# First matmuls on 512 tokens and second matmuls in passes of 16 blocks, in a transformer layer on eight cores

## The chip, the cores and the metric

The kernel runs on all 8 cores of one Trainium2 chip. Each core takes two of the 16 sequences (4096 tokens) and needs nothing from the others. The time is that of the slowest core, in microseconds (us) on the device.

## The reference

One layer on x of 16 x 2048 x 1024 in float32, with attention of one head (128 wide, causal) and a feed-forward part beside it, both on the same normalized input:

```python
xn = _layernorm(x, axis=-1)
Q, K, V = xn @ Wq, xn @ Wk, xn @ Wv
logits = einsum('bqd,bkd->bqk', Q, K) * 128 ** -0.5        # causal mask, softmax
attn_out = (softmax(logits) @ V) @ Wo
hidden = xn @ W1 + b1                                       # 1024 -> 4096
imag = w_imag * sin(theta + hidden * 0.1)
phase = cos(theta) * w_real + sin(theta) * w_imag
act = relu(hidden + phase * imag * 0.1)
x = x + attn_out + act @ W2 + b2                            # 4096 -> 1024
```

## The kernel before, in words

**Work.** A core's 4096 tokens are 16 groups g of 256 (GT), each of two tiles of 128 tokens. Everything is multiplied in bf16. The 4096 hidden features are 32 blocks c of 128. The first matmuls of a unit (g, c), F1, are 8 matmuls of 256 columns (line 532) into one of two psW banks. ACT then takes the sine of the bank (line 540, into one of two ss), DVE combines it with the bank (line 554, into one of two u2) and applies bias and relu (line 573, into one of 12 rb). The second matmuls of a unit, F2, are 4 matmuls of 512 columns (line 624) that add into four psO banks, two token tiles by two halves of the 1024 outputs. A run of units that adds into psO without a break is a pass. When it ends, DVE adds the four banks into X (line 582, evict), and the last pass of a group is stored (line 592).

**Order.** PE, DVE, ACT, POOL and SP each carry out one list in order, and the lists are written out by a planner. Time is counted in slots: slot u issues F1 of unit u, then what `plan` holds for the slot, then the F2 of the units that lag behind by LAG = 5 (9 in the first 62 slots, fewer in stretches). Groups 0 and 1 share their weights as these arrive: the first 64 units go through both, block by block, and their F2 is cut into five passes each (blocks 0-5, 6-11, 12-17, 18-24, 25-31). From group 2 on a group is one pass of 32 blocks.

**Weights.** W1 and W2 come in 26 pieces each (20 of one block, 6 of two), cast from float32 to bf16 on the way; a block is 0.262 MB in bf16. POOL issues them all in one list (lines 203 and 210), with Wqkv and Wo between, 54 DMAs. POOL also computes the roots of the layer norm (line 299) and issues the b2 adds.

**Residual and b2.** X has five buffers of 128 tokens. x is loaded a second time for the residual, a DMA on POOL's queue adds b2 to it (line 749), and the evictions add psO. For groups 0 and 1 the X of the norm stays as residual: b2 is added after the fourth pass, and evict waits for that (`t_res`) in the last pass alone:

```python
dve.after(done, t_res[g][tt] if final else None)
```

**Layer norm.** DVE takes mean and variance of a tile (lines 290 to 296), POOL the root, DVE normalizes (line 306). Tiles 0 to 7 are transposed on PE (line 317) and copied to xn by ACT or DVE; later ones by a DMA on SP's queue (line 339). Tile 4 is loaded at slot 16, its statistics are in slot 21, and the first F1 waits for tiles 0 and 1.

**Attention.** Per group Q and K (line 350), V (line 370); per tile of 128 queries the logits (line 400) go to lg (float32), DVE finds the maximum, ACT loads the exp table, takes exp into pr and loads the sine's table again (lines 436 to 441), DVE scales pr (line 446), a DMA on SP's queue transposes it to pT (line 459; by PE for the first six tiles), PE multiplies by V (line 483), and Wo is added into psO (line 603). lg and pT are separate buffers.

**At the start** PE runs 140 matmuls of 128 columns on a tile of ones (line 223) until tile 0 is there.

Of the kernel before, what the change touches and what calls it, by code (L numbers as in the profile page):

```python
# [10 lines left out]
BF16 = mybir.dt.bfloat16  # L11
# [13 lines left out]
GT = 256  # L25
NG = NTOK // GT
GPS = T // GT
QSCALE = float(DK) ** -0.5
LNEPS = 1e-5
LAG = 5  # L30
NRB = 12
XBAR = 4
WARM = 140
VMASK = 6
RELU_ACT = 16
HEAD = 4
NWIDE = 8
# [55 lines left out]
def build_nc():  # L93
    nc = bass.Bass("TRN2", target_bir_lowering=False)
# [16 lines left out]
    with ExitStack() as ctx:  # L111
# [20 lines left out]
        mask_sb = sbuf("mask_sb", [128, 128], BF16)  # L132
        X = [sbuf(f"X{i}", [128, D]) for i in range(5)]
        xn_tm = sbuf("xn_tm", [128, D], BF16)
        xn = [sbuf(f"xn{i}", [128, NCD * GT], BF16) for i in range(3)]
# [5 lines left out]
        pT = sbuf("pT", [128, T], BF16)  # L141
        diag = sbuf("diag", [128, 128], BF16)
        o_fm = [sbuf(f"o_fm{i}", [128, GT], BF16) for i in range(2)]
        rb = [sbuf(f"rb{i}", [128, GT], BF16) for i in range(NRB)]
        ss = [sbuf(f"ss{i}", [128, GT], BF16) for i in range(2)]
        u2 = [sbuf(f"u2{i}", [128, GT]) for i in range(2)]
        bn = [sbuf(f"bn{i}", [128, 12]) for i in range(2)]
        mv = [sbuf(f"mv{i}", [128, 2]) for i in range(2)]
        rs = [sbuf(f"rs{i}", [128, 2]) for i in range(2)]
        mx = sbuf("mx", [128, 8])  # L150
        sm = [sbuf(f"sm{i}", [128, 2]) for i in range(2)]
# [14 lines left out]
        l_b2 = [land(f"l_b2_{i}") for i in range(5)]  # L166
# [8 lines left out]
        l_o = [[land(f"l_o{i}{h}") for h in range(2)] for i in range(5)]  # L175


        t_x = {}

        def load_x(tile, buf, *free):  # L180
            sp.after(*free)
            t_x[tile] = l_x[buf].start(sp, lambda e: e.dma_start(
                X[buf][:], x_in[tile * 128:(tile + 1) * 128, :]))

        t_const = l_const.start(sp, lambda e: e.dma_start(fp_sb[:], fpar))
        t_idn = l_idn.start(act, lambda e: e.dma_start(idn_sb[:], idn))

        t_half = {}
        for tile in range(4):
            t_half[tile] = l_h[tile].start(sp, lambda e, tile=tile: e.dma_start(  # L190
                X[tile][:, 0:512], x_in[tile * 128:(tile + 1) * 128, 0:512]))
            t_x[tile] = l_x[tile].start(act, lambda e, tile=tile: e.dma_start(
                X[tile][:, 512:D], x_in[tile * 128:(tile + 1) * 128, 512:D]))
        t_mask = l_mask.start(sp, lambda e: e.dma_start(mask_sb[:], maskd))
# [22 lines left out]

        t_ones = dve.mark(lambda e: e.memset(diag[:], 1.0))
# [11 lines left out]

# [4 lines left out]
        tmp = [lg[:, i * NCF:(i + 1) * NCF] for i in range(6)]  # L235
        act.do(lambda e: e.preload_act_table_set("trig_and_small"))
        def angles():
# [43 lines left out]
        xn_buf = [g % 3 for g in range(NG)]  # L281
        t_tm_free = {}
        f1_done = {}
        ln_ix = [0]

        def ln_stats(tile, buf):
            i = ln_ix[0] % 2
            ln_ix[0] += 1
            dve.after(t_half.get(tile, t_x[tile]))
            dve.do(lambda e: e.bn_stats(bn[i][:, 0:6], X[buf][:, 0:512]))  # L290
            dve.after(t_x[tile])
            t = dve.mark(lambda e: e.bn_stats(bn[i][:, 6:12], X[buf][:, 512:1024]))  # L292
            dve.after(t)
            t = dve.mark(lambda e: e.bn_aggr(mv[i][:], bn[i][:]))
            dve.after(t)
            t = dve.mark(lambda e: e.tensor_scalar(  # L296
                rs[i][:, 0:1], mv[i][:, 1:2], LNEPS, None, ALU.add))
            pool.after(t, t_const)
            t = pool.mark(lambda e: e.tensor_tensor(  # L299
# [641 lines left out]
```

How the kernel before makes its waits and increments, by code:

```python
    def after(self, *tokens):  # L57
        for tok in tokens:
            if tok is None:
                continue
            sem, value = tok
            if self.passed.get(sem.name, 0) >= value:
                continue
            self.passed[sem.name] = value
            self.items.append(lambda e, sem=sem, value=value: e.wait_ge(sem, value))
# [4 lines left out]
    def mark(self, fn):  # L70
        self.count += 1
        self.items.append(lambda e: fn(e).then_inc(self.sem, 1))
        return (self.sem, self.count)
# [13 lines left out]
    def start(self, queue, fn):  # L87
        self.n += 16
        queue.do(lambda e: fn(e).then_inc(self.sem, 16))
        return (self.sem, self.n)
```

## Time and profile before

| what | value |
|---|---|
| timed runs | 1017.62, 1202.02, 1210.2 us; median 1202.02 |
| profiled execution's own time | 1015.5 us |
| its span, slowest core | 1014.0 us (1012.6 to 1014.0 over the cores) |
| granted TensorE clock of its cores | 0.999 to 1.000 |
| busy: PE, DVE, ACT, POOL | 996.4, 614.6, 395.5, 77.0 us |

The span runs from a core's first instruction to its last; the execution's own time has the ends around it as well. A busy PE is not a PE at its peak, since matmuls overlap: what a matmul costs is read from the distance between starts, not from the mean duration of one. Idle time of an engine that is not the bound costs nothing.

### The profile page before, as it was taken

The numbers are of one execution on the slowest core, as the hardware profiler recorded it, in microseconds if no ns is written. First come the engines' busy times: TensorE is split into PE (matmuls) and PEld (weight loads), VectorE is DVE, ScalarE is ACT, GpSimd is POOL, SyncE is SP. The second block draws the span as 40 slices with busy tenths as digits, with TensorE's granted clock in tenths as the row PEclk, the third lists the DMA queues.
The fourth block names the chain that finished last, engine by engine and source line by source line (L and its number), as shares of the span: only waits on it lengthen the run. The fifth ranks groups of instructions, "written<-read, shape, count | busy, mean of one in ns | idle before, by whom it ended". The sixth has DMA issues, their size and how long they took to land.

```text
span 1014.0 us, 21143 instructions; the slowest of 8 cores (1012.6 to 1014.0 us)
## 1 busy us (share of the span) xinstructions
PE 996.4 (98%) x7341; PEld 685.1 (68%) x7341; DVE 614.6 (61%) x1585; ACT 395.5 (39%) x740; POOL 77.0 (8%) x122
## 2 busy tenths in 40 slices
PE   7899999999999999999999999999999999999998
PEld 7566567676666766667676666766667676676665
DVE  5666766656666666665655565666566656655544
ACT  2355433434444344442433444334443434444321
POOL 5700000100000000000000001000000100000000
PEclk9999999999999999999999999999999999999999
DMA  9999952533325342353422324342452633414421
GB/s 173 176 180 175 180 122 65 124 84 75 76 77 116 89 112 51 87 116 88 117 70 74 68 70 115 82 103 65 91 99 64 128 88 74 90 43 103 103 44 43
DMA packets 89657, 98.86 MB, mean 97 GB/s; under 512 B 62032, under 2 KB 62160, under 8 KB 89552
## 3 DMA queue, kind: packets, MB, share of 16 engines
q1 hardware_dynamic: 76448, 61.82, 23.6%
q0 software_dynamic: 12384, 34.61, 21.0%
q10 hardware_dynamic: 720, 1.08, 0.4%
q8 instruction: 60, 0.98, 0.4%
q14 instruction: 45, 0.37, 0.1%
HBM read 84.02 MB, written 16.78 MB: 99 GB/s over the span
## 4 chain that ended last, share of the span: by engine, by line
PE 90%; DMA 4%; DVE 2%; POOL 1%; issue 1%; ACT 0%; DVEq 0%; ACTq 0%; POOLq 0%
PE psW L532 41%; PE psO L624 41%; DMA W_sb<-w 3%; PE psA L350 3%; PE psA L483 1%; PE psA L400 1%; PE psA L370 1%; DVE X L582 1%; PE psO L603 1%; DMA X<-x 1%; POOL W_sb L203 1%; POOL W_sb L210 1%; DVE u L554 0%; POOL rs L299 0%; DVE bn L292 0%
## 5 line engine op out<-in xcount | busy, mean ns | idle before, releaser
L532 PE MATMUL psW<-xn,W_sb 128*128 128x256 bf16 x4048 | 517.0, 273 | 6.3 <-DVE u L554 5.0
L624 PE MATMUL psO<-W_sb,rb 128*128 128x512 bf16 x2048 | 505.2, 379 | 3.1 <-DMA W_sb<-w 2.4
L532 PEld LDWEIGHTS psW<-xn,W_sb 128*128 128x128 bf16 x4048 | 393.2, 98 | 137.0 <-issue 9.8
L540 ACT ACTIVATE ss<-psW,ph_sb 128x256 bf16<-128x256 f32 x506 | 236.7, 474 | 563.9 <-PE psW L532 366.2
L554 DVE SCALAR_TENSOR_TENSOR u<-ss,Rp_sb,psW 128x256 f32<-128x256 bf16 x506 | 242.4, 479 | 290.8 <-ACT ss L540 289.7
L624 PEld LDWEIGHTS psO<-W_sb,rb 128*128 128x128 bf16 x2048 | 199.4, 98 | 171.8 <-issue 5.9
L573 DVE TENSOR_SCALAR rb<-u,fp_sb 128x256 bf16<-128x256 f32 x506 | 177.8, 351 | 46.6 <-DVE u L554 22.2
L299 POOL TENSOR_TENSOR rs<-rs,fp_sb 128x1 f32<-128x1 f32 x32 | 19.2, 599 | 566.7 <-DVE rs L296 446.3
L582 DVE TENSOR_TENSOR X<-psO,X 128x512 f32<-128x512 f32 x96 | 59.9, 682 | 3.6 <-PE psO L624 3.5
L749 POOL DMA_DIRECT2D X<-b2rep x32 | 28.6, 893 | 314.6 <-DMA X<-x 300.1
L414 DVE TENSOR_SCALAR_CACHE_REDUCE lg<-psA 128x512 f32<-128x512 f32 (+2 forms) x74 | 43.9, 593 | 0.0
L436 ACT ACT_TABLE_LOAD x32 | 41.1, 1283 | 0.6
L441 ACT ACT_TABLE_LOAD x32 | 41.1, 1283 | 0.6
L438 ACT ACTIVATE pr<-lg,mx 128x128 bf16<-128x128 f32 (+15 forms) x32 | 38.5, 1202 | 0.4
L350 PE MATMUL psA<-xn,Wqkv_sb 128*128 128x256 bf16 x256 | 30.6, 273 | 0.0
L400 PE MATMUL psA<-K_fm,Q_fm 128*128 128x512 bf16 (+2 forms) x80 | 27.8, 347 | 0.0
L350 PEld LDWEIGHTS psA<-xn,Wqkv_sb 128*128 128x128 bf16 x256 | 25.0, 98 | 2.9
L306 DVE TENSOR_SCALAR xn_tm<-X,mv,rs 128x1024 bf16<-128x1024 f32 x29 | 23.4, 808 | 0.3
L290 DVE BATCH_NORM_STATS2 bn<-X 128x6 f32<-128x512 f32 x32 | 22.0, 687 | 1.4 <-DMA X<-x 1.4
L443 DVE RECIPROCAL sm<-sm 128x1 f32<-128x1 f32 x32 | 5.2, 164 | 27.4 <-ACT pr L438 27.3
L292 DVE BATCH_NORM_STATS2 bn<-X 128x6 f32<-128x512 f32 x32 | 21.6, 675 | 0.0
L483 PE MATMUL psA<-pT,V_tm 128*128 128x128 bf16 x272 | 20.4, 219 | 0.0
(66 smaller groups left out, 274.7 us busy)
## 6 DMA issues: line engine op xcount, KB each, us to landing
X<-x SPq DMA_DIRECT2D x56, 512.0 KB, 5.7
X<-b2rep POOLq DMA_DIRECT2D x32, 512.0 KB, 5.7
out<-X SPq DMA_DIRECT2D x64, 256.0 KB, 3.9
W_sb<-w POOLq DMA_DIRECT2D x40, 256.0 KB, 28.1
W_sb<-w POOLq DMA_DIRECT2D x12, 512.0 KB, 70.5
X<-x ACTq DMA_DIRECT2D x4, 256.0 KB, 9.0
X<-x SPq DMA_DIRECT2D x4, 256.0 KB, 8.2
Wqkv_sb<-wqkv POOLq DMA_DIRECT2D x1, 768.0 KB, 23.3
```

The lines of the kernel that those rows point to most:

```text
L350: fn = lambda e, k=k, col=col, w=w: e.matmul(psA[b][:, col:col + GT], w[:, k * DK:(k + 1) * DK], xg[:, k * GT:(k + 1) * GT], start=(k == 0 ...
L400: fn = lambda e: e.matmul(psA[b][:, 0:w], Q_fm[:, half * 128:(half + 1) * 128], K_fm[:, si * 512:si * 512 + w], start=True, stop=not on_pe ...
L414: t = dve.mark(lambda e: e.tensor_scalar(lg[:, si * 512:si * 512 + seen], psA[b][:, 0:seen], 1.0, None, ALU.mult, ALU.max, accum_out=mx[:, ...
L436: act.do(lambda e: e.preload_act_table_set("exp_and_others"))
L438: state["exp"] = t_exp[J] = act.mark(lambda e: e.activation(pr[:, 0:n], lg[:, 0:n], AF.Exp, bias=mx[:, 5:6], accum_out=sm[J % 2][:, 0:1]))
L441: act.do(lambda e: e.preload_act_table_set("trig_and_small"))
L532: fn = lambda e, k=k: e.matmul(bank[:, 0:GT], w1_block(c, k), xg[:, k * GT:(k + 1) * GT], start=(k == 0), stop=(k == NCD - 1), skip_group_ ...
L540: t_sin[u] = act.mark(lambda e: e.activation(sines, bank[:, 0:GT], AF.Sin, scale=0.1, bias=ph_sb[:, c:c + 1]))
L554: t_stt[u] = dve.mark(lambda e: e.scalar_tensor_tensor(u2[u % 2][:], sines, Rp_sb[:, c:c + 1], bank[:, 0:GT], ALU.mult, ALU.add))
L573: t_relu[u] = dve.mark(lambda e: e.tensor_scalar(rb_of[u][:], u2[u % 2][:], b1c[:, c:c + 1], 0.0, ALU.add, ALU.max))
L582: partial[g, i] = bank_out[i] = dve.mark(lambda e: e.tensor_tensor(xt[:, h * 512:(h + 1) * 512], psO[i][:], xt[:, h * 512:(h + 1) * 512], ...
L624: fn = lambda e, i=i, tt=tt, h=h, u=u, c=c: e.matmul(psO[i][:], rb_of[u][:, tt * 128:(tt + 1) * 128], W2_sb[:, c * D + h * 512:c * D + (h ...
```

## The change

- A unit is now a block of 128 features on 512 tokens (S, c): one matmul of 512 columns in place of two of 256, with one ss and one u2 for all units. The first four blocks are done in two halves of 256 columns, since tiles 2 and 3 come later. Q and K of 512 tokens are 8 matmuls of 512 columns each.
- F2 still works on half groups h of 256 tokens, in passes of 16 blocks, half 0 and half 1 in turn; for the first 512 tokens the passes are blocks 0-7, 8-15, 16-31. F2 lags behind F1 by 10 slots; a slot has one F1 and, usually, two turns (a turn is the 4 matmuls of one half of one block). The last three blocks of a pass are one turn. The relu writes into two rings, 11 places for half 0 and 19 for half 1.
- `evict` waits for `t_res` wherever it exists. For the first 512 tokens b2 is added in slots 18 and 19 (half 0) and 22 and 23 (half 1).
- xn has two buffers of 512 tokens. Later tiles of the norm all pass through X4; the residual has X0 to X3. Tile 4 is loaded at once, its statistics are in slot 7 and its norm in slot 8.
- pT lies in the upper half of lg, so the logits of a tile wait until the weighted V of the tile before is done. All tiles from 4 on use the DMA transpose.
- Tiles 0 and 2 are normalized on ACT (scale and shift), tiles 1 and 3 on DVE. The weights are issued in the order of a computed due time, all before the slots begin.
- The scratch for POOL's DMA descriptors is set to 8192.

```diff
 NCF = DFF // 128
-GT = 256
-NG = NTOK // GT
-GPS = T // GT
+GT = 512
+NS = NTOK // GT
+SPS = T // GT
+HT = 256
 QSCALE = float(DK) ** -0.5
...
-LAG = 5
-NRB = 12
...
+NRA = 11
+NRB = 19
+LAG = 10
...
+    nc = bass.Bass("TRN2", target_bir_lowering=False, dynamic_dma_scratch_size=8192)
...
+        xn = [sbuf(f"xn{i}", [128, NCD * GT], BF16) for i in range(2)]
...
+        pT = lg[:, T // 2:T].bitcast(BF16)
...
+        ss = sbuf("ss", [128, GT], BF16)
+        u2 = sbuf("u2", [128, GT])
...
+        NU = NS * NCF
+        passes = [(h, a, b) for a, b in ((0, 8), (8, 16), (16, 32)) for h in range(2)]
+        passes += [(2 * S + h, a, b) for S in range(1, NS) for a, b in ((0, 16), (16, 32))
+                   for h in range(2)]
+        home = lambda u: psW[u % 2] if u < 2 or u >= HEAD else psO[u - 2]
+        before = lambda u: u - 4 if u < HEAD + 2 else u - 2
...
+        def f1_part(u, lo, hi):
+            S, c = divmod(u, NCF)
+            pe.after(t_w1[PIECE_OF[c]], t_stt.get(before(u)))
+            pe.after(*[t_xn[4 * S + tt] for tt in range(lo // 128, hi // 128)])
...
+                    home(u)[:, lo:hi], w1_block(c, k),
+                    xn[S % 2][:, k * GT + lo:k * GT + hi],
...
+        def f1(u):
+            S = u // NCF
+            t = f1_done[S] = f1_part(u, 0, GT)
+            activate(u, t)
+        def activate(u, t):
+            c = u % NCF
+            bank = home(u)
+            act.after(t, t_ph, t_stt.get(u - 1))
...
+                ss[:], bank[:], AF.Sin, scale=0.1, bias=ph_sb[:, c:c + 1]))
+            dve.after(t_sin[u], t_rp, t_ph, t_relu.get(u - 1))
             t_stt[u] = dve.mark(lambda e: e.scalar_tensor_tensor(
...
+                u2[:], ss[:], Rp_sb[:, c:c + 1], bank[:], ALU.mult, ALU.add))
+            (i, free_i), (j, free_j) = (ring.pop(0) for ring in rb_free)
+            rb_of[u] = (i, j)
+            dve.after(t_stt[u], free_i, free_j)
+            t_relu[u] = dve.mark(lambda e: e.tensor_scalar(
+                rb_v[:, i:j + 1:j - i, :], u2[:].rearrange("p (n t) -> p n t", t=HT),
+                b1c[:, c:c + 1], 0.0, ALU.add, ALU.max))
...
+        def evict(h, i, done, final):
+            tt, half = divmod(i, 2)
+            xt = X[res_buf(h, tt)]
+            dve.after(done, t_res.get((h, tt)))
+            partial[h, i] = bank_out[i] = dve.mark(lambda e: e.tensor_tensor(
+                xt[:, half * 512:(half + 1) * 512], psO[i][:],
+                xt[:, half * 512:(half + 1) * 512], ALU.add))
...
+        def turn(h, cs, first, last, final):
+            us = [(h // 2) * NCF + c for c in cs]
+            for u, c in zip(us, cs):
+                pe.after(t_relu[u], t_w2[PIECE_OF[c]])
...
+                    pe.after(bank_out[i])
+                for u, c in zip(us, cs):
+                    fn = lambda e, i=i, tt=tt, half=half, u=u, c=c: e.matmul(
+                        psO[i][:], rb_half(u, h % 2, tt),
+                        W2_sb[:, c * D + half * 512:c * D + (half + 1) * 512],
+                        start=first and c == cs[0], stop=last and c == cs[-1],
...
+        turns_of = {}
+        slot = LAG
+        for h, a, b in passes:
+            n = b - a
+            counts = [1] + [2] * (n // 2 - 2) + [3]
+            c = a
+            for s, count in enumerate(counts):
+                ends = s == len(counts) - 1
+                groups = [list(range(c, c + count))] if ends else [
+                    [c + i] for i in range(count)]
+                for cs in groups:
+                    turns_of.setdefault(slot + s, []).append(
+                        (h, cs, cs[0] == a, ends, ends and b == NCF))
+                c += count
+            slot += len(counts)
+        LAST = slot
...
+        def plan_ln(S):
+            base = NCF * (S - 1)
+            slots = (((2, 7, 8, 9), (9, 14, 15, 16), (16, 20, 21, 22), (22, 26, 27, 28))
+                     if S == 1 else
+                     [((-4 if S == 2 else -7) if tt == 0 else 8 * tt - 8, 8 * tt - 1, 8 * tt, 8 * tt)
+                      for tt in range(4)])
+            for tt, (s_load, s_stats, s_norm, s_move) in enumerate(slots):
+                tile = 4 * S + tt
+                at(base + s_load, lambda tile=tile: load_x(tile, 4, ln_t.get(tile - 1)))
+                at(base + s_stats, lambda tile=tile: stats(tile, 4))
+                at(base + s_norm, lambda tile=tile: norm(tile))
+                if S == 1:
+                    at(base + s_move, lambda tile=tile: trans(tile))
...
+                    at(base + s_move, lambda tile=tile: ln_move(tile, ln_t[tile]))
...
+        def plan_tile(J, l0, e0, t0, w0):
+            for si in range(n_seg(J)):
+                at(l0 + si // 2, lambda si=si: logits(J, si))
+            at(e0, lambda: expo(J))
+            at(t0, (lambda: probs_t(J)) if J < 4 else (lambda: probs_move(J)))
+            at(w0, lambda: weighted(J))
...
+        def plan_att(S):
+            base = NCF * S
+            if S == 0:
+                at(8, lambda: project_q(0))
+                at(9, lambda: project_k(0))
+                at(10, lambda: project_v(0))
+                for tt in range(4):
+                    plan_tile(tt, 11 + 6 * tt, 12 + 6 * tt, 14 + 6 * tt, 16 + 6 * tt)
...
+                at(base, lambda: project_q(S))
+                at(base + 1, lambda: project_k(S))
+                at(base + 6, lambda: project_v(S))
+                for tt in range(4):
+                    plan_tile(4 * S + tt, base + 3 + 8 * tt, base + 5 + 8 * tt,
+                              base + 5 + 8 * tt, base + 9 + 8 * tt)
+            at(base + LAG + 19, lambda: wo_share(2 * S))
+            at(base + LAG + 27, lambda: wo_share(2 * S + 1))
...
+        def add_b2(h, tt, *ready):
+            buf = res_buf(h, tt)
             pool.after(*ready)
-            t = l_b2[buf].start(pool, lambda e: e.dma_start(
+            t_res[h, tt] = l_b2[buf].start(pool, lambda e: e.dma_start(
                 X[buf][:], b2rep, accum_op=ALU.add))
...
+        def load_res(h, tt):
+            buf = res_buf(h, tt)
+            load_x(2 * h + tt, buf, *((l_o[buf][i].sem, l_o[buf][i].n) for i in range(2)))
...
+        def plan_res(S):
+            base = NCF * S
+            for half in range(2):
+                h = 2 * S + half
+                for tt in range(2):
+                    if S == 0:
+                        at(LAG + 8 + 4 * half + tt, lambda h=h, tt=tt: add_b2(
+                            h, tt, partial[h, 2 * tt], partial[h, 2 * tt + 1]))
+                        continue
+                    s = base + LAG - 5 + 8 * half + 2 * tt
+                    at(s, lambda h=h, tt=tt: load_res(h, tt))
+                    at(s + 2, lambda h=h, tt=tt: add_b2(
+                        h, tt, t_x[2 * h + tt, res_buf(h, tt)]))
...
+        tms = [lg[:, 512 * i:512 * (i + 1)].bitcast(BF16) for i in range(4)]
...
+        need = []
+        slot_us = lambda s: 1.73 * min(s, LAG) + 3.45 * max(s - LAG, 0)
+        for p in range(NPIECE):
+            need.append((slot_us(FIRST[p]), 0, 1, p))
+            first_turn = min(s for s in turns_of for h, cs, *_ in turns_of[s]
+                             if h == 0 and FIRST[p] in cs)
+            need.append((slot_us(first_turn) + 1.73, 0, 2, p))
+        need.append((slot_us(8), 1, 3, 0))
+        need.append((slot_us(LAG + 19), 1, 4, 0))
+        need = [(which, p) for _, _, which, p in sorted(need)]
...
+        pool.after(t_half[0], t_x[0, 0])
+        load_next(2)
...
+        n0 = ln_norm_act(0, 0, ln_shift(0, r0), tms[0])
...
+        n1 = ln_norm(1, 1, r1, tms[1], None)
...
+        n2 = ln_norm_act(0, 2, s2, tms[2])
...
+        n3 = ln_norm(1, 3, r3, tms[3], None)
+        load_next(len(need))
...
+        for u in range(HEAD):
+            activate(u, f1_part(u, HT, GT))
+        bank_out[0], bank_out[1] = t_stt[2], t_stt[3]
```

## Rows read from the trace of the kernel before

**Rows 1.** The page: span, DMA in 40 slices, DMA issues (count, size, median us to landing).
```profile
span 1014.0 us, 21143 instructions; the slowest of 8 cores (1012.6 to 1014.0 us)
...
DMA  9999952533325342353422324342452633414421
...
X<-b2rep POOLq DMA_DIRECT2D x32, 512.0 KB, 5.7
```

**Rows 2.** Waits of PE from 200 us to the end: us in total, times, longest.
```profile
PE psW L532 <- DVE u L554: 0.5, 1, 0.5
```

**Rows 3.** Chain that ended last, in order of time: start us, us, what.
```profile
310.39 1.75 PE psW L532 x16
...
340.78 2.59 PE psO L624 x12
...
463.54 0.89 PE psA L483 x16
```

**Rows 4.** Timeline: the first F1 and the last F2 (start us, us).
```profile
16.18 1.03 PE L532 MATMUL psW<-xn,W_sb 128*128 128x256 bf16 x8 [0.92 <-ACT xn L329]
...
1004.57 5.34 PE L624 MATMUL psO<-W_sb,rb 128*128 128x512 bf16 x24
```

**Rows 5.** Groups by line: count, busy us, mean ns of one, idle before.
```profile
L554 DVE SCALAR_TENSOR_TENSOR u<-ss,Rp_sb,psW 128x256 f32<-128x256 bf16 x506 | 242.4, 479 | 290.8 <-ACT ss L540 289.7
L540 ACT ACTIVATE ss<-psW,ph_sb 128x256 bf16<-128x256 f32 x506 | 236.7, 474 | 563.9 <-PE psW L532 366.2 <-DVE rb L573 125.2 <-DVE X L582 38.9
...
L573 DVE TENSOR_SCALAR rb<-u,fp_sb 128x256 bf16<-128x256 f32 x506 | 177.8, 351 | 46.6 <-DVE u L554 22.2 <-PE psW L532 1.4
L582 DVE TENSOR_TENSOR X<-psO,X 128x512 f32<-128x512 f32 x96 | 59.9, 682 | 3.6 <-PE psO L624 3.5
```

**Rows 6.** Timeline of POOL: weight issues after the fourth root, and the fifth root.
```profile
19.10 0.57 POOL L210 DMA_DIRECT2D W_sb<-w  x1
...
41.57 2.08 POOL L210 DMA_DIRECT2D W_sb<-w  x3
58.00 0.56 POOL L299 TENSOR_TENSOR rs<-rs,fp_sb 128x1 f32<-128x1 f32 x1 [14.34 <-DVE rs L296]
```

**Rows 7.** Last three weight issues, first two b2 issues: starts, us to landing.
```profile
L210 POOL DMA_DIRECT2D W_sb<-w x3: 1030/1031/1037, 41.6 to 42.6; - x3
...
DMA to landing us min/median/max: 79.2/83.5/86.2
...
L749 POOL DMA_DIRECT2D X<-b2rep x1: 973/973/973, 122.4 to 122.4; - x1
...
DMA to landing us min/median/max: 8.9/8.9/8.9
...
L749 POOL DMA_DIRECT2D X<-b2rep x1: 860/860/860, 123.6 to 123.6; - x1
...
DMA to landing us min/median/max: 10.3/10.3/10.3
```

**Rows 8.** DMA queues from 20 to 45 us: packets, MB, share of 16 engines.
```profile
q0 software_dynamic: 2045, 4.19, 105.4%
```

**Rows 9.** Stretches: us, busy (instructions) of PE, PEld, DVE, ACT, POOL, PEclk, DMA.
```profile
2.40:3.40 1.00, 1.00 (x12) 1.00 (x11) 0.00 (x0) 0.00 (x0) 0.00 (x0) 1.00 0.96 100
...
8.00:10.00 2.00, 2.00 (x40) 2.00 (x38) 1.72 (x5) 0.00 (x0) 1.04 (x2) 1.00 0.96 273
```

**Rows 10.** Timeline of ACT and DVE from an exp of 2048 columns on.
```profile
932.23 2.00 ACT L438 ACTIVATE pr<-lg,mx 128x2048 bf16<-128x2048 f32 x1
934.14 0.19 ACT L438 ACTIVATION_READ_ACCUMULATOR pr<-lg,mx 128x1 f32 x1
934.34 1.28 ACT L441 ACT_TABLE_LOAD   x1
...
934.70 0.75 DVE L446 TENSOR_SCALAR pr<-pr,sm 128x2048 bf16<-128x2048 bf16 x1
```

**Rows 11.** The tile pT over the span: its transposes, issue to landing.
```profile
DMA to landing us min/median/max: 2.2/3.7/5.1
```

More of the change, by code:

```diff
@@ L165, in build_nc @@
         l_mask = land("l_mask")
-        l_b2 = [land(f"l_b2_{i}") for i in range(5)]
+        l_b2 = [land(f"l_b2_{i}") for i in range(4)]
         l_w1 = [land(f"l_w1_{i}") for i in range(NPIECE)]
@@ L417, in logits @@
             top = si if seen else si - 1
-            if last and not on_pe:
+            if last:
                 top += 1
@@ L488, in weighted @@
                     pe.do(fn)
-            state["pv"] = t = pe.mark(fn)
-            act.after(t, wo_done[g - 2] if g >= 2 else None)
+            state["lg"] = t = pe.mark(fn)
+            act.after(t, wo_done[h - 2] if h >= 2 else None)
             t_o[J] = bank_free[b] = act.mark(lambda e: e.copy(
-                o_fm[g % 2][:, half * 128:(half + 1) * 128], psA[b][:, 0:128]))
-        passes = [(g, a, b) for a, b in ((0, 6), (6, 12), (12, 18), (18, 25), (25, 32))
-                  for g in range(2)]
@@ L578, in evict @@
-        def evict(g, i, done, final):
-            tt, h = divmod(i, 2)
-            xt = X[res[g][tt]]
-            dve.after(done, t_res[g][tt] if final else None)
-            partial[g, i] = bank_out[i] = dve.mark(lambda e: e.tensor_tensor(
-                xt[:, h * 512:(h + 1) * 512], psO[i][:],
-                xt[:, h * 512:(h + 1) * 512], ALU.add))
-            return bank_out[i]
-        def store(g, i, t):
-            tt, h = divmod(i, 2)
-            buf = res[g][tt]
-            tile = 2 * g + tt
-            sp.after(t)
-            return l_o[buf][h].start(sp, lambda e: e.dma_start(
-                out[tile * 128:(tile + 1) * 128, h * 512:(h + 1) * 512],
-                X[buf][:, h * 512:(h + 1) * 512]))
@@ L601, in wo_share @@
+        def wo_share(h):
+            pe.after(t_wo, t_o[2 * h], t_o[2 * h + 1])
             for i in range(4):
[L602 to L605 removed]
+                tt, half = divmod(i, 2)
+                fn = lambda e, i=i, tt=tt, half=half: e.matmul(
+                    psO[i][:], o_fm[h % 2][:, tt * 128:(tt + 1) * 128],
+                    Wo_sb[:, half * 512:(half + 1) * 512], start=False,
@@ new lines, in build_nc, with load_next @@
+        need.append((slot_us(8), 1, 3, 0))
+        need.append((slot_us(LAG + 19), 1, 4, 0))
+        need = [(which, p) for _, _, which, p in sorted(need)]
+        t_late = {}
+        def load_next(n):
+            for _ in range(min(n, len(need))):
+                which, p = need.pop(0)
+                if which == 1:
+                    load_w1(p)
+                elif which == 2:
+                    load_w2(p)
+                elif which == 3:
+                    t_late["qkv"] = l_wqkv.start(
+                        pool, lambda e: e.dma_start(Wqkv_sb[:], wqkv))
+                else:
+                    t_late["wo"] = l_wo.start(pool, lambda e: e.dma_start(Wo_sb[:], wo))
@@ L851, in build_nc @@
+        for slot in range(LAST):
+            if HEAD <= slot < NU:
                 f1(slot)
-            elif slot == NU:
-                relu(NU - 1)
             for fn in plan.pop(slot, []):
                 fn()
-            while nxt < NU and slot - nxt >= lag.get(slot, LAG):
-                end = end_of[nxt]
-                ns = [nxt] if nxt < end - 2 else list(range(nxt, end + 1))
-                if len(ns) > 1 and slot < end + min(3, lag.get(slot, LAG)):
-                    break
-                assert all(turns[n][0] < slot for n in ns)
-                f2(ns)
-                nxt = ns[-1] + 1
@@ L864, in build_nc @@
-        assert nxt == NU and not plan and not after_turn
-        for buf in range(5):
+            for args in turns_of.pop(slot, []):
+                turn(*args)
+        assert not plan and not turns_of
+        for buf in range(4):
             for h in range(2):
-                if l_o[buf][h].n:
-                    sp.after((l_o[buf][h].sem, l_o[buf][h].n))
+                sp.after((l_o[buf][h].sem, l_o[buf][h].n))
         with nc.Block() as block:
```

535 lines of the change are left out of this document (167 added, 368 removed).

## The prediction

> **What bounds the kernel now.** I read the page first: the span is 1014.0 us, and the DMA engines are full for the first five of 40 slices and at a third to a half afterwards [rows 1]. Then PE's waits after 200 us: 0.5 us in 814 [rows 2], so from there on the kernel is as long as its matmuls. What a matmul costs is read from the chain of waits, where whole runs of them stand back to back [rows 3]: 12 of 512 columns take 2.59 us (215.8 ns each), 16 of 256 columns 1.75 us (109.4), 16 of 128 columns 0.89 us (55.6).
>
> The sum for the kernel before: first matmuls 4096 x 109.4 = 448.1; second 2048 x 215.8 = 442.0; Q and K 256 x 109.4 = 28.0; V 256 x 55.6 = 14.2; weighted V 272 x 55.6 = 15.1; logits 14.7 (34,816 columns at these rates); Wo 64 x 215.8 = 13.8; 48 transposes after the start 2.7; 47 other small ones 2.6: 981.2 us. The first F1 starts at 16.2 and the last matmul ends at 1009.9 [rows 4], 993.7 us later, so only 12.5 us are lost, nearly all while weights are loading. 4.1 us of tail follow, and the profiled execution's own time, 1015.5, is 1.5 above the span. That execution lies 2.1 below the lowest of the three timed runs and 186.5 below their median of 1202.02, so the sum is for an execution like the profiled one, with a granted clock of 1.00.
>
> **Wide first matmuls.** 4096 matmuls become 2016 of 512 columns and 64 of 256 (the first four blocks are still done in halves); Q and K halve to 128. F1: 435.1 + 7.0; Q and K 27.6; 29 small matmuls fewer, 1.6 us. The new total is 973.2, a gain of 8.0 us (F1 6.0, Q and K 0.4, the small ones 1.6), and with PE as the bound that is all that the width can bring. No row has F1 at 512 columns; second matmuls have that shape, and the bounds are 215.8 and 218.8 (nothing gained, 6.0 us more). I take the first.
>
> **The activation chain.** One ss and one u2 now serve every unit, so sine, combine and relu of 512 columns run one after another. Means at 256 columns are 474, 479 and 351 ns [rows 5]: unscaled 1.30 us, a lower bound, doubled 2.61, an upper one. I take 2.0, between them, as part of each duration doesn't grow with the columns. A slot (one F1 of 1.73 us and two half turns of 1.73) lasts 3.45. Evictions rise from 96 to 136 (24 for the first 512 tokens, 16 for each other): 40 x 0.68 = 27 us more on DVE [rows 5]; they stand in the last slot of a pass, and the next pass needs its bank only after an F1 of 1.73 us. No cost on PE while DVE is not held.
>
> **The start.** Tiles 0 and 2 are normalized on ACT, 1 and 3 on DVE. A DVE norm leads to the same transposes and copies, and F1 can't start before them: 16.2 us stays, give or take 1. X4 is now loaded at once instead of in slot 16; the number of X loads ahead of the last weight stays four.
>
> **POOL.** It still issues all weights first; the 47 after its fourth root take the 24.6 us that the trace shows for them (19.1 to 43.7) [rows 6]. The root of tile 4, before at 58.0, is now asked for in slot 7, behind them. DVE's norm in slot 8 waits for it to about 44, with the combine of slot 9 queued behind, and F1 of slot 11 waits for that: about 46 us, where its weights alone (16 pieces of 68) would allow 43 (128.8 - 52 x 1.56 - 3 x 1.6). That is 3 us, and costs nothing if the next step holds.
>
> **The b2 adds, which I expect to set the time.** In the first 512 tokens, passes are blocks 0-7, 8-15, 16-31 of each half. The diff issues b2 for half 0 in slots 18 and 19, and the evictions of pass (0, 8-15), in slot 21, wait for it: evict now waits for t_res in every pass, not in the last alone. Before, b2 was issued at 122.4, when the weights were almost done. POOL's transfers show one order of service: the last three weight pieces, issued at 41.6 to 42.6, land 79.2 to 86.2 us later, so the last at 128.8; the b2 pair, issued at 122.4 and 123.6, lands at 131.3 and 133.9, after 8.9 and 10.3 us [rows 7], where the median of all is 5.7 [rows 1]. A b2 issued in slot 18, behind the same 68 pieces, therefore lands at about 131.3 (and 133.9, 136.5, 139) whenever it is issued. The pace of the weights can't improve: the engines are full, and q0 moves 4.19 MB in 25 us, a piece of 0.262 MB in 1.56 [rows 8].
>
> When would PE be there? The work up to and with the first turn of slot 22 is 39.8 (23 blocks of F1) + 21.6 (25 half turns) + 5.3 (Q, K, V) + 2.2 (five transposed tiles) + 0.9 (attention, idle work) = 69.8 us. From 16.2, with the POOL wait, that is about 89 us, and its 42 pieces have landed by 128.8 - 26 x 1.56 - 2 x 1.6 = 85 (two X tiles, in float32 as large as a piece). Slot 22's turn waits for bank 0 of the eviction that waits for b2, so PE stands still for some 43 us. Evictions of 0.68 us: 132.0, 132.7, then with the second b2 134.6 and 135.3; the turn ends at 135.5. The b2 of half 1 is in time (139, for evictions in slot 25 at about 146).
>
> From there: 973.2 - 69.8 = 903.4 to 1038.9. One us for small waits, 4.1 for the tail, 1.5 to the execution's time. After the standstill I add 1.7 us for the clock: in the first microseconds PE starts 12 matmuls of 128 columns in a microsecond, later 20 [rows 9]; four such microseconds lose 1.7, though the granted clock reads 1.00 in both rows. None of the trace's rows shows an idle stretch of this length later on, so 0 to 3 are its bounds. Sum: 1038.9 + 1 + 1.7 + 4.1 + 1.5 = 1047.2; I say 1048, 3.2% above the profiled execution.
>
> [...]
>
> **The smaller descriptor scratch.** [...]
>
> [...] No run here shows the smaller size.
>
> **Rivals.** A, the other side: b2 overtakes the weights, as a transfer alone does (5.7 us), and nothing stands still. Then 16.2 + 973.2 + 10 (most of the old loss while loading) + 4.1 + 1.5 = 1005, within 2%; if the scratch held POOL to 77 as well, 79 + 946 + 6.6 = 1032. For it: the b2 adds are another kind of transfer. Against: same queue, and the landing ladder of rows 7. It decides if b2 lands before slot 21 ends, about 88 us.
>
> B: the attention slots. Logits, exp and weighted V of a tile now share lg with pT and follow each other within eight slots. An exp of 2048 columns holds ACT for 2.00 + 0.19 and two table loads of 1.28 = 4.8 us, and DVE scales for 0.75 [rows 10], so the sine of slot 6 is 2.1 us late; F1 of slot 8 comes 8.6 us after F1 of slot 5 and needs a combine that ends at about 7.2. Slack 1.4; the transpose of pT lands in at most 5.1 us [rows 11] of the 8 that are left. If the slack were gone and each of the 28 moved tiles cost 1 us: 1076.
>
> C: wide matmuls gain nothing: 1048 + 6 = 1054.
>
> **How the numbers follow.** Forecast 0.80, its own range 1040 to 1060 (weights landing 5 us earlier or later, clock 0 to 3, steps above); A 0.10; B 0.07; C 0.03. The range 1036 to 1064 leaves out A and B and a little of the forecast. A measurement of this kernel can tell 2%, here 20 us: slower means above 1036. That is B, C and nearly all of the forecast, 0.88; within 2% is A and the forecast's lower edge, 0.11; faster, below 995, would need all of the 12.5 us lost and all of the 8.0 gained: 0.01.
>
> **What would show it.** Right: the longest wait of DVE is an eviction of psO into X (or PE's for it) of some 40 us that ends at about 131, released by the b2 DMA; POOL issues that b2 before 90 us and its landing time is over 40 us; PE's slices between 90 and 130 us are empty; after 200 us PE waits under 3 us, and F1 runs at about 1.73 us for 8. Wrong: b2 landing in under 15 us, or PE busy through that stretch (A); PE waits at exp slots in the later stretch (B); 8 wide matmuls in 1.75 us (C).

## The result, and the profile after

The changed kernel takes **1048.5 us** (median of nine executions, 1047.9 to 1191.1). The kernel before took 1015.9 on the same chip (median of ten, from 1015.2). The ratio is 1.032 with an interval of 1.0309 to 1.0331: slower by 3.2%, against 1048 in the forecast. (The 1202.02 shown at the top is put down to what the changed kernel's 1191.1 shows, the cores of one die at a granted clock of about 0.85; the forecast counts from the profiled execution's 1015.5, and the ratio leaves such executions out.)

The profiled execution took 1048.29 us with a span of 1046.7, where the one of before took 1015.5 with 1014.0. Of the page, the lines that answer to [rows 1] and [rows 5], with the shares of PE and of the granted clock in 40 slices, and the shares of the chain that ended last:

```profile
span 1046.7 us, 15037 instructions; the slowest of 8 cores (1043.3 to 1046.7 us)
...
PE   8896089999999999999999999999999999999998
...
PEclk9999589999999999999999999999999999999999
DMA  9999912354136421265223431265113551143303
...
PE 89%; another core or an unknown queue 4%; POOL 3%; DVE 2%; issue 1%; DMA 1%; ACT 0%; ACTq 0%; DVEq 0%; POOLq 0%
...
L537 DVE SCALAR_TENSOR_TENSOR u<-ss,Rp_sb,psW 128x512 f32<-128x512 bf16 x254 | 189.8, 747 | 311.4 <-ACT ss L534 277.3
...
L534 ACT ACTIVATE ss<-psW,ph_sb 128x512 bf16<-128x512 f32 x254 | 174.5, 687 | 651.1 <-PE psW L517 482.9
L542 DVE TENSOR_SCALAR rb<-u,fp_sb 128x512 bf16<-128x512 f32 x256 | 125.0, 488 | 41.3 <-DVE u L537 22.8
L556 DVE TENSOR_TENSOR X<-psO,X 128x512 f32<-128x512 f32 x136 | 85.8, 685 | 57.9 <-DMA X<-b2rep 39.5
...
X<-b2rep POOLq DMA_DIRECT2D x32, 512.0 KB, 5.8
```

A slice is 26.2 us. PE is empty in the fifth (105 to 131 us) and a third idle in the fourth; the rest of the span looks like before. The last line is a warning: the median of all 32 b2 adds is 5.8 us to landing, about as before (5.7). Four of the 32 are late and two of them cost the time, and a median doesn't show them.

Who made PE idle stands in the view of waits (engine and line, what it waited for: us in total, times, longest):

```profile
PE psO L588 <- DVE X L556: 40.0, 8, 37.3
...
DVE X L556 <- DMA X<-b2rep: 39.5, 2, 38.3
...
PE psW L517 <- DVE u L537: 2.5, 1, 2.5
```

PE waited for an eviction on DVE, and the eviction waited for a b2 DMA. The issues of the two DMAs by POOL, from 60 to 75 us (count; ns of the issuing instruction; when), and how long until they landed, to be laid beside [rows 7]:

```profile
L686 POOL DMA_DIRECT2D X<-b2rep x2: 1457/1531/1605, 69.6 to 70.4; - x2
...
DMA to landing us min/median/max: 62.1/62.9/63.8
```

A load of x of the same 512 KB, issued in between by SP and so on another queue:

```profile
L189 SPq DMA_DIRECT2D X<-x x1: 328/328/328, 71.1 to 71.1; - x1
...
DMA to landing us min/median/max: 8.8/8.8/8.8
```

It lands after 8.8 us. So 62 us is not what every transfer takes at that time; it is what one takes that stands behind POOL's list. The traces of all twelve runs show the same order: on each of the eight cores POOL's 86 DMAs land in the order in which they were issued.

And the timelines of DVE and of PE around the standstill:

```profile
131.75 1.29 DVE L556 TENSOR_TENSOR X<-psO,X 128x512 f32<-128x512 f32 x2 [38.28 <-DMA X<-b2rep]
134.30 1.29 DVE L556 TENSOR_TENSOR X<-psO,X 128x512 f32<-128x512 f32 x2 [1.25 <-DMA X<-b2rep]
```

```profile
94.66 0.61 PE L334 MATMUL psA<-idn_sb,xn_tm 128*128 128x128 bf16 x8
132.59 1.18 PE L588 MATMUL psO<-W_sb,rb 128*128 128x512 bf16 x2 [37.32 <-DVE X L556]
135.13 1.18 PE L588 MATMUL psO<-W_sb,rb 128*128 128x512 bf16 x2 [1.36 <-DVE X L556]
136.11 3.62 PE L517 MATMUL psW<-xn,W_sb 128*128 128x512 bf16 x8
139.53 0.52 PE L412 MATMUL psA<-K_fm,Q_fm 128*128 128x384 bf16 x1
139.84 2.20 PE L588 MATMUL psO<-W_sb,rb 128*128 128x512 bf16 x8
141.88 1.89 PE L517 MATMUL psW<-xn,W_sb 128*128 128x512 bf16 x8
```

This closes the account. PE stops at 95.3 with the transposes of slot 22 done and starts its turn at 132.6; 1.4 us more go while the second b2 lands. From start to start, the F1 behind them takes 3.4 us where 1.73 is usual, at a granted clock of 0.50 (below); with the two rows that follow, the stretch from 136.11 to 141.88 takes 5.8 us where its matmuls usually take 3.6. 37.3 + 1.4 + about 2.2 for the clock is 40.9 us of loss. The first experiment has no standstill and needs 989.0 us from its first F1 (19.31) to the end of its span (1008.3); the changed kernel needs 1029.5 (1046.7 - 17.23). The difference is 40.5. Up to the turn of slot 22 the first experiment is the slower of the two by 1.4 us, so about 1 us is left over.

### The profile page after: what moved, and what is told of

It reads as the page before. It is cut to its first block, busy times and chain, and to the rows that moved or that the text cites. A ratio compares the mean times of both kernels' runs of the same rounds, so it can differ in the third digit from the quotient of the medians.

```text
span 1046.7 us, 15037 instructions; the slowest of 8 cores (1043.3 to 1046.7 us)
## 1 busy us (share of the span) xinstructions
PE 990.3 (95%) x5071; PEld 476.6 (46%) x5168; DVE 557.4 (53%) x1128; ACT 326.9 (31%) x451; POOL 78.9 (8%) x122
## 4 chain that ended last, share of the span: by engine, by line
PE 89%; another core or an unknown queue 4%; POOL 3%; DVE 2%; issue 1%; DMA 1%; ACT 0%; ACTq 0%; DVEq 0%; POOLq 0%
PE psO L588 41%; PE psW L517 40%; PE psA L363 2%; PE psA L484 1%; PE psA L412 1%; PE psA L386 1%; POOL W_sb L215 1%; PE psO L571 1%; DVE X L556 1%; POOL W_sb L208 1%; DMA X<-x 1%; POOL tiny L305 0%; PE psA L334 0%; DVE xn_tm L315 0%
## 5 line engine op out<-in xcount | busy, mean ns | idle before, releaser
L588 PE MATMUL psO<-W_sb,rb 128*128 128x512 bf16 x1988 | 478.7, 380 | 43.2 <-DVE X L556 40.0
L517 PE MATMUL psW<-xn,W_sb 128*128 128x512 bf16 (+1 forms) x2019 | 481.5, 380 | 6.6 <-DVE u L537 2.5
L534 ACT ACTIVATE ss<-psW,ph_sb 128x512 bf16<-128x512 f32 x254 | 174.5, 687 | 651.1 <-PE psW L517 482.9
L537 DVE SCALAR_TENSOR_TENSOR u<-ss,Rp_sb,psW 128x512 f32<-128x512 bf16 x254 | 189.8, 747 | 311.4 <-ACT ss L534 277.3
L517 PEld LDWEIGHTS psW<-xn,W_sb 128*128 128x128 bf16 x2048 | 201.2, 98 | 245.6 <-issue 10.7
L542 DVE TENSOR_SCALAR rb<-u,fp_sb 128x512 bf16<-128x512 f32 x256 | 125.0, 488 | 41.3 <-DVE u L537 22.8
L556 DVE TENSOR_TENSOR X<-psO,X 128x512 f32<-128x512 f32 x136 | 85.8, 685 | 57.9 <-DMA X<-b2rep 39.5
L293 DVE BATCH_NORM_STATS2 tiny<-X 128x6 f32<-128x512 f32 x64 | 41.3, 682 | 2.2 <-ACT lg L321 1.0
L442 ACT ACTIVATE pr<-lg,tiny 128x128 bf16<-128x128 f32 (+15 forms) x32 | 38.5, 1202 | 0.4
L363 PE MATMUL psA<-xn,Wqkv_sb 128*128 128x512 bf16 x125 | 29.8, 379 | 0.2
L484 PEld LDWEIGHTS psA<-lg,V_tm 128*128 128x128 bf16 x272 | 17.8, 98 | 7.3
## 6 DMA issues: line engine op xcount, KB each, us to landing
W_sb<-w POOLq DMA_DIRECT2D x12, 512.0 KB, 70.4
```

Of the source, the lines that this page charges most:

```text
L293: return dve.mark(lambda e: e.bn_stats(bn[i][:, 6 * h:6 * h + 6], X[buf][:, 512 * h:512 * h + 512]))
L363: fn = lambda e, k=k: e.matmul(psA[b][:], w[:, k * DK:(k + 1) * DK], xn[S % 2][:, k * GT:(k + 1) * GT], start=(k == 0), stop=(k == NCD - 1 ...
L484: fn = lambda e, c=c: e.matmul(psA[b][:, 0:128], V_tm[:, c * 128:(c + 1) * 128], pT[:, c * 128:(c + 1) * 128], start=(c == 0), stop=(c == ...
L517: fn = lambda e, k=k: e.matmul(home(u)[:, lo:hi], w1_block(c, k), xn[S % 2][:, k * GT + lo:k * GT + hi], start=(k == 0), stop=(k == NCD - ...
L534: t_sin[u] = act.mark(lambda e: e.activation(ss[:], bank[:], AF.Sin, scale=0.1, bias=ph_sb[:, c:c + 1]))
L537: t_stt[u] = dve.mark(lambda e: e.scalar_tensor_tensor(u2[:], ss[:], Rp_sb[:, c:c + 1], bank[:], ALU.mult, ALU.add))
```

## The experiments

The theory: b2 stands behind the weight pieces in POOL's queue, and since evictions now wait for it in the first pass already, DVE and then PE stop until the queue is empty. The rivals: the stop belongs to something else that the change made (eviction of every pass, shared activation buffers, the attention slots), or the late b2 is a matter of the accumulating transfer and not of its place. Each experiment has its own runs of the kernel before on its chip.

**1. b2 later.** The four adds are issued four slots later, so that they follow the evictions that would wait for them (evict waits only for an add that has been issued):

```diff
-                        at(LAG + 8 + 4 * half + tt, lambda h=h, tt=tt: add_b2(
+                        at(LAG + 12 + 4 * half + tt, lambda h=h, tt=tt: add_b2(
```

> Changed kernel, with b2 for the first 512 tokens issued after the second pass (slots 22, 23, 26, 27 for 18, 19, 22, 23), so that only the last evictions wait for it. Theory (b2 lands behind the weights at about 131 us whenever it is issued, and the eviction of the second pass waits for it): b2 still lands at 131 to 139 us, the last evictions of half 0 come after that, PE goes through the turn of slot 22 at 95 us without a stop, and the time is 95.1 + 903.4 + 5 to 7 = 1003 to 1006 us. Rival (the standstill belongs to the add of b2 itself or to the new passes, not to its place): the stop moves with the add, and the time stays above 1040.

Measured: 1009.98 (1008.95 to 1010.48), ratio to the kernel before 0.9922 [0.9907, 0.9937]. From 3.2% slower to 0.8% faster by one number in one line; the interval lies below 1, and the gain is less than the 2% that the prediction counts as told apart. The b2 issues of this kernel, the slot that stood still before, and PE's and the clock's slices on its page:

```profile
L686 POOL DMA_DIRECT2D X<-b2rep x4: 858/896/917, 98.9 to 118.0; - x4
...
DMA to landing us min/median/max: 23.6/30.4/36.5
```

```profile
98.78 1.28 PE L588 MATMUL psO<-W_sb,rb 128*128 128x512 bf16 x4
```

```profile
PE   7799999999999999999999999999999999999998
...
PEclk9999999999999999999999999999999999999999
```

The first b2 is issued 29 us later than in the changed kernel and lands about as late (134.2 us, where it was 131.7); but nobody waits for it, and the turn of slot 22 runs through. The rival that the stop belongs to the passes or to the attention falls: they are all still there. The time is 4 us above what was expected, and that stands at the start: the first F1 begins at 19.31 in this execution, behind the identity (`PE psA L334 <- DMA idn_sb<-idn: 4.5`), and later PE waits 3.1 us for tile 4's norm.

**2. b2 first.** The four adds are issued at the start, after 16 entries of the planned list and ahead of the rest of it, and those of plan_res go:

```diff
+        load_next(16)
+        for tile, t in enumerate((n0, n1, n2, n3)):
+            add_b2(tile // 2, tile % 2, t)
         load_next(len(need))
```

> Changed kernel, with the four b2 adds placed in POOL's list after the 23rd weight DMA, ahead of the other 31; every eviction still waits for them. Theory (one order of service on POOL's queue): b2 lands at 58 to 68 us, some 35 to 45 us after its issue, in place of 62 to 64 us after, no eviction waits over 8 us, and the weights behind it land 10.6 us later (four of 2.65), the last at about 139; the time is 1004 to 1014 us. Rival (b2 is served when the engines get to it, whatever its place in the list): it lands with the last weights, and the time stays above 1040.

Measured: 1015.66 (1013.92 to 1118.41), ratio 0.998 [0.997, 0.999]. The standstill is gone here too. The issues, and PE's waits:

```profile
L686 POOL DMA_DIRECT2D X<-b2rep x4: 1065/1555/2052, 26.9 to 28.6; - x4
...
DMA to landing us min/median/max: 33.8/36.8/39.7
```

```profile
PE psW L517 <- DMA W_sb<-w: 4.4, 1, 4.4
```

The same transfers land at 61 to 68 us, where the changed kernel's come down at 131 and later. So neither the accumulation nor b2's source makes them late: their place in the queue does. And the place isn't free: the time is 1.7 us above the range that was expected. The weights that now stand behind four transfers of 512 KB come later, and PE waits 4.4 us for a weight at 70.2, and its next F1 runs at half the usual pace (3.4 us; the granted clock is 0.50 from 70 to 74 us). That is a wait that neither the changed kernel nor experiment 1 has; with its 4.4 us and the 1.7 of the slow F1 it is about as large as the distance between the two experiments' medians (5.7 us).

**3. Narrow first matmuls again,** on top of experiment 1: f1 in two parts of 256 tokens.

```diff
-            t = f1_done[S] = f1_part(u, 0, GT)
+            f1_part(u, 0, HT)
+            t = f1_done[S] = f1_part(u, HT, GT)
```

> The kernel with the later b2, and each first matmul of 512 columns cut into two of 256 (16 matmuls for 8). Theory (a matmul of 256 columns takes 109.4 ns, one of 512 215.8): 252 x 8 x 3.0 ns = 6.0 us more than the kernel with the later b2. Rival (width gains nothing by itself): within 1 us of it.

Measured: 1013.68 (1013.22 to 1014.59), ratio 0.9962 [0.9948, 0.9975]. By medians 3.7 us above experiment 1. The start hides part of it, as the first F1 came at 17.24 here and at 19.31 there: from the first F1 to the end of the span it is 994.8 against 989.0, so 5.8 us, where the prediction had 6.0. An F1 in the chain of this kernel and of the one of experiment 4, which has it 512 wide:

```profile
500.87 1.75 PE psW L517 x16
```

```profile
502.36 1.73 PE psW L517 x8
```

16 matmuls of 256 columns take 1.75 us, eight of 512 take 1.73. The width saves 0.02 us an F1, some 250 times: 5 us.

**4. The early wait alone, in the kernel before.** Nothing of the change but two lines: in groups 0 and 1 every eviction waits for b2 once it has been issued, and it is issued after the second pass of each group instead of the fourth:

```diff
-            dve.after(done, t_res[g][tt] if final else None)
+            dve.after(done, t_res[g][tt] if g in t_res else None)
...
-            after_turn[turn_of[p + 1] - 1] = [lambda g=g: [
+            after_turn[turn_of[p - 3] - 1] = [lambda g=g: [
```

> The kernel before, with nothing changed but b2 of groups 0 and 1 issued after the second pass of each instead of the fourth, and every eviction that comes after waiting for it. Theory: the eviction of the third pass (at about 90 us) waits until b2 lands at 131 us, PE stands still for 30 to 40 us, and the time is 1040 to 1052 us with narrow matmuls and no other part of the change. Rival: without the new passes and buffers the wait is absorbed, and the time is below 1025.

Measured: 1057.62 (1057.34 to 1057.89), ratio 1.0392 [1.0371, 1.0412]. The kernel before, with narrow matmuls, its old passes and its old start, has the same standstill at the same place (waits, and PE's timeline):

```profile
PE psO L624 <- DVE X L582: 39.3, 4, 37.5
...
DVE X L582 <- DMA X<-b2rep: 40.3, 2, 39.1
```

```profile
132.63 1.18 PE L624 MATMUL psO<-W_sb,rb 128*128 128x512 bf16 x2 [37.53 <-DVE X L582]
```

PE starts again at 132.63; in the changed kernel at 132.59. The span is 42.3 us longer than before's (1056.3 against 1014.0), and the time is some 5 us above what was expected: 38.8 us are the two waits for evictions. The granted clock is 0.50 up to 140 us here as well: from 136.10 to 141.39 us the matmuls take 5.3 us where they usually take 3.0. That is 2.3 of the 3.5 us that are left; the cause of the other 1.2 is open.

**5. X4 later, the start.** With the stop gone, what is left above a sum of matmuls lies in the first 40 us. On top of experiment 1, tile 4's X load waits for the third tile's statistics and the first four tiles' slots are 1 to 3 later:

```diff
-            slots = (((2, 7, 8, 9), (9, 14, 15, 16), (16, 20, 21, 22), (22, 26, 27, 28))
+            slots = (((4, 10, 11, 12), (11, 15, 16, 17), (17, 21, 22, 23), (23, 27, 28, 29))
...
-                at(base + s_load, lambda tile=tile: load_x(tile, 4, ln_t.get(tile - 1)))
+                at(base + s_load, lambda tile=tile: load_x(
+                    tile, 4, t_stt[1] if tile == 4 else ln_t.get(tile - 1)))
```

> The kernel with the later b2, and the load of tile 4 after the second combine instead of at once, its statistics and norm in slots 10 and 11 for 7 and 8 (later tiles moved by one slot). Theory (the load of tile 4 competes with the first weight piece, and DVE's norm in slot 8 waits for POOL's list): F1 starts at about 16.2 us for 17.2 and the PE wait of 3 us before the transposes of tile 4 is gone: 3 to 4 us less than the kernel with the later b2 (ratio to before 0.988 to 0.990). Rival (weights bound the start anyway): the same within 1 us.

Measured: 1007.83 (1007.65 to 1042.9), ratio 0.992 [0.9906, 0.9935], where the kernel before took 1016.3. The same kernel on another chip, as the partner of the runs below:

> The kernel with later b2 and later tile 4 once more, on the same chip as the one before, as its measure: ratio to before 0.990 to 0.994.

1008.47 (1007.65 to 1137.99), ratio 0.9913 [0.9898, 0.9929]. The 3.1 us wait ahead of tile 4's transposes is 0.7, and the first F1 starts at 15.9 to 17.8 over the cores (15.0 to 18.8 in the second execution), where experiment 1 has 16.9 to 19.3. The expectation of 3 to 4 us failed: by the ratios the step is worth 0.2 to 0.9 us over experiment 1, and the intervals don't tell it apart from nothing.

**6. The identity first.** On top of experiment 1, the identity is loaded on ACT's queue right after the constants:

> The kernel with the later b2, and the identity matrix loaded on ACT's queue ahead of the halves of x, as before the change, instead of behind them on SP's. Theory (in the run with the later b2 the first transposes waited 4.5 us for it, and F1 started at 19.3): F1 starts at 17 us at the latest and the time is 2 to 3 us less. Rival (that wait was a chance of one execution): the same within 1 us.

Measured: 1012.74 (1012.11 to 1081.81), ratio 0.9967 [0.9954, 0.998]. The expectation failed: first F1 at 18.0 to 20.0, later and not earlier. PE no longer waits for the identity, but for tile 0's norm, and that is late because DVE's statistics now wait for X's second half, which stands behind the constants and the identity on ACT's queue (DVE's timeline of this kernel; the one of experiment 1 has both halves' statistics run without a wait from 9.01 us on):

```profile
11.22 0.69 DVE L293 BATCH_NORM_STATS2 tiny<-X 128x6 f32<-128x512 f32 x1 [2.11 <-DMA X<-x]
```

**7. Both, with more idle work,** on top of the kernel of 5 (idle_work 24 for 10, identity on ACT):

> All three together: later b2, tile 4 later, identity first, and 24 idle matmuls for 10 ahead of the first F1, so that PE works until its weights are there. Theory: the first F1 at 16.2 us at full clock, no wait above 1 us but the 2.5 us for the combine in slot 6; 5 to 7 us less than with the later b2 alone, 1003 to 1005 us where the kernel before takes 1016 to 1018 (ratio 0.986 to 0.989). Rival (the start is bound by the weights): 1008 and more.

Measured: 1009.0 (1008.41 to 1009.88), ratio 0.9931 [0.9918, 0.9944]; first F1 at 17.8 to 20.6. Again not earlier; the expectation failed.

**8. The norm of tiles 0 and 2 back on DVE,** on top of 7:

```diff
-        n0 = ln_norm_act(0, 0, ln_shift(0, r0), tms[0])
+        n0 = ln_norm(0, 0, r0, tms[0], None)
...
-        s2 = ln_shift(0, r2)
-        n2 = ln_norm_act(0, 2, s2, tms[2])
+        n2 = ln_norm(0, 2, r2, tms[2], None)
```

> As the one before, with tiles 0 and 2 normalized on DVE as well, as before the change (the shift is left out too). Theory (ACT's norm of 1024 columns takes 1.24 us, DVE's 0.81, and DVE has other work between): within 1 us of the one before. Rival (the split over ACT and DVE is what brings the first F1 forward): 1 to 3 us slower.

Measured: 1009.54 (1008.75 to 1011.02), ratio 0.9936 [0.9922, 0.9949], within 0.6 us of 7. That part of the change, the norm on two engines, gives nothing that can be measured here.

**9. The order of loads of the kernel before,** on top of 5: constants on SP ahead of the first halves, identity on ACT ahead of the second halves:

```diff
-        t_const = l_const.start(act, lambda e: e.dma_start(fp_sb[:], fpar))
+        t_const = l_const.start(sp, lambda e: e.dma_start(fp_sb[:], fpar))
+        t_idn = l_idn.start(act, lambda e: e.dma_start(idn_sb[:], idn))
...
-        t_idn = l_idn.start(sp, lambda e: e.dma_start(idn_sb[:], idn))
```

> Later b2 and later tile 4, and at the start the queue order of the kernel before: the constants on SP's queue and the identity on ACT's, each ahead of its halves of x. Theory (the constants, 68 KB, ahead of the second halves on ACT's queue are what brings the second statistics of tile 0 from 0.6 us behind the first to 1 to 3 us, and F1 from 14.8 to 16.2 over the cores to 16 to 20): F1 starts at 14.8 to 16.5 on all cores and the time is 1 to 3 us below that of the kernel with tile 4 later (ratio to before 0.989 to 0.991). Rival (ACT's norm, or the weights, bind the start): F1 at 17 or later, ratio 0.992 or more.

Measured: **1007.13** (1006.57 to 1008.5), ratio 0.9903 [0.9889, 0.9917], where the kernel before took 1017.4: the best version, 1.0% under the kernel before and some 4% under the changed one. The first F1 starts at 14.8 to 16.7 on all cores (before: 14.8 to 16.2; after: 16.7 to 18.0). Against the second run of experiment 5 it is 1.3 us less, and the intervals overlap, so it isn't shown that the order of loads is worth that. One sentence of the expectation doesn't hold: the second halves' statistics "behind the first" were read from a timeline that puts both halves of a tile in one row after the change, as they share a code line there, so the gaps compared different things. The F1 starts don't hang on it.

## Why the prediction was right, and the step of it that failed

The mechanism held, and with it the time. The step that failed is the time at which PE reaches slot 22's turn, and in it the statement of the activation step that the chain costs PE nothing; it is told under "When PE gets there".

**The b2 adds.** The step that carried the forecast held in each link. The pair was issued at 69.6 to 70.4, as the slots said, behind the whole list of weights, and landed at 131.7 and 134.2 (forecast 131.3 and 133.9, read from the landings in [rows 7]). Evictions start at 131.75, PE at 132.6, and the turn ends at 136.1 (forecast 135.5, with an undiminished clock). Experiment 2 shows the premise by itself (ahead in the list, it lands at 61 to 68 us), experiment 1 that the stop hangs on the wait, and experiment 4 that this one part of the change makes it, without the others. Rival A (b2 overtakes) fell: 62 us to landing and not 6.

**When PE gets there.** I had 89 us, from 16.2 for the start, 69.8 of work and 3 of waiting for POOL, and it is 95.3. POOL's term was 0.5 us and not 3. What the sum lacks is this: F1 starts at 17.2 and not 16.2; its first sixteen matmuls take 3.4 us where 1.75 is usual (granted clock 0.50 from 18 to 21 us); and PE waits 2.5 us for a combine in slot 6, with a granted clock of 0.50 behind it. PE's timeline, and the stretch from 35 to 36 us (columns as under "The clock" below):

```profile
28.26 3.40 PE L517 MATMUL psW<-xn,W_sb 128*128 128x512 bf16 x15
34.19 7.03 PE L517 MATMUL psW<-xn,W_sb 128*128 128x512 bf16 x24 [2.53 <-DVE u L537]
41.05 1.89 PE L363 MATMUL psA<-xn,Wqkv_sb 128*128 128x512 bf16 x8
...
35.00:36.00 1.00, 1.00 (x4) 0.44 (x3) 0.89 (x2) 0.00 (x0) 1.00 (x4) 0.50 1.03 170
```

Those 24 matmuls take 6.9 us from start to start where 5.2 is usual. The error is in the activation step: it held the chain against a slot of 3.45 us, with two half turns in it, but F2 lags by 10 slots, so the first ten slots have none and an F1 can follow every 1.73 us. The prediction's own 2.0 us per unit is longer than that. So F1 of slot 11 starts at 51.7 and not 46. As the end of the stop was set by the queue, this cost nothing: the standstill is 37.3 us instead of 43. The same landing would have given the same time with any arrival before 131. It was a step that could be wrong without harm here. Without the stop it counts: the 2.5 us wait stands in the best version too, with a granted clock of 0.50 from 33 to 35 us behind it (some 4 us together), and none of the experiments touched it.

**Width.** The forecast of 8.0 us from fewer and wider matmuls has its main term confirmed: 5.0 to 5.8 measured where 6.0 was forecast (experiment 3), and an F1 takes 1.73 us. Rival C fell. From 160 us on, PE waits 0.3 us in experiments 1 and 9, so the matmuls are the bound there, as before [rows 2].

**The activation chain.** I took 2.0 us per unit; the sines of the first units start at 25.7, 27.3, 29.0 and 30.7, so 1.7 us apart, the time of an F1. The means of 512 columns are 687, 747 and 488 ns (page above), 1.4 to 1.6 times those of 256 [rows 5], 1.92 us one after another, near the value taken; but with the sine of the next unit beside the relu of this one, the pace is 1.7. PE had run ahead by the time of the first sine and waited for the chain once, 2.5 us. Evictions, 136 of 0.685 us, are as forecast. Of the attention slots (rival B) nothing is seen: from 140 us on PE waits 0.5 us for evictions in the changed kernel.

**The clock.** The 1.7 us for it were about 2.2. The granted clock after the standstill (PE, PEld, DVE, ACT, POOL busy, clock, DMA share, GB/s):

```profile
110.00:120.00 10.00, 0.00 (x0) 0.00 (x0) 0.00 (x0) 0.00 (x0) 0.00 (x0) 0.50 1.04 174
...
137.00:139.00 2.00, 2.00 (x6) 0.70 (x5) 0.43 (x1) 0.00 (x0) 0.00 (x0) 0.50 0.05 10
139.00:141.00 2.00, 2.00 (x7) 0.78 (x6) 0.26 (x1) 0.69 (x1) 0.00 (x0) 0.63 0.00 0
141.00:143.00 2.00, 2.00 (x11) 0.92 (x10) 1.78 (x6) 0.00 (x0) 0.00 (x0) 1.00 0.00 0
```

PE stops at 95.3; the granted clock reads 1.00 up to 99 us and 0.50 from 100 us on. It is still 0.50 when the matmuls start again, till about 140, and 1.00 from 141 on. The prediction had its loss from the start of the kernel [rows 9], where 12 matmuls instead of 20 start in a microsecond; the granted clock reads 1.00 in those rows, so they alone didn't show that it was the clock. That the standstill brings a slow start back was an estimate; this run shows it, with a granted clock of 0.50 in the standstill and over the first matmuls behind it.

**The scratch** cost nothing, and the sum has no term for it: POOL's list of weights ends at about 45 us, with no hold in it: after the fourth root its DMAs start 0.53 us apart in the mean, where it was 0.52 before. (The issuing instruction itself takes 0.88 us in the mean of all 54 where it took 0.75; the starts show that this didn't slow the list.) At most 39 DMAs were outstanding at once (42 in experiment 2), and these went through without a hold. No run shows one, nor the 77 us to which the second sum of rival A has the scratch hold POOL, with the 79 that follows from it; in their place the list of weights ended at 44 to 47 us over the eight cores, and F1 of slot 11 started at 51.7.

**The sum.** 1047.2 was worked out and 1048.29 came. The errors inside it are each 1 us or so: the turn ends 0.6 later, from there to the last matmul (1043.4) it is 907.3 where 906.1 was forecast, and the tail is 3.3 and not 4.1. One larger error (the arrival) had no weight.

## What to carry to other kernels

A transfer that somebody waits for doesn't belong behind a bulk prefetch on the same queue: here it took 62 us to landing there, while one of the same size on another queue took 8.8. If it can't go ahead of it, put the wait where the result is needed last: here only an early pass's evictions came before the add could land, and moving it by four slots turned 3.2% slower into 0.8% faster. When a wait is moved earlier, look up when its releaser lands, by the landings of what stands ahead of it and not by the median of the group; the price of such a stop is the time at which that transfer lands, less the time at which the engine arrives, and what the lower clock behind it costs (here 132.6 less 95.3 us, and about 2.2 for the clock).

## What the runs showed of the hardware

The stop costs more than its length. After 37 us without a matmul the granted clock is 0.50 for some 7.5 us more on the profiled core (132.6 to about 140: two pairs of matmuls, then F1 without a gap), and in experiment 2 the granted clock is 0.50 for the 4 us behind a wait of 4.4 us, with an F1 of 3.4 us instead of 1.73. In the best version the first 16 first matmuls still take 2.7 us, where 1.75 is the usual time (granted clock 0.50 from 16 to 18 us). In experiment 7, with 24 idle matmuls instead of 10 ahead of them, they take 1.75 us on the profiled core, but they also start later, so what the idle work is worth isn't shown. Idle work during the standstill wasn't tried.

In the first microseconds the order of small loads goes with when PE starts. Over cores and versions the first F1 starts between 14.8 and 20.6 us, and the identity, 32 KB ahead of X's second halves on ACT's queue, went with the latest first F1 (17.7 to 20.6, constants on ACT too) and with the earliest (14.8 to 16.7, constants on SP). The traces show one difference: where constants and identity are both on ACT's queue (experiments 6 to 8), the second half of tile 0 is the third load there and lands at 9.6 to 11.5 us over the cores; in all other versions it is the second and lands at 5.9 to 9.7. That this alone makes PE late was not tried; the expectations of experiments 6 and 7 on the order were wrong.

A norm of 1024 columns takes 1.24 us on ACT and 0.81 on DVE, from the timelines of the changed kernel. The split over the two engines has to make up for that, and by experiment 8 nothing is left of it that can be measured.
